# Which engine copies out the first chunk of transposes in the bias attention

**Profiler page.** One profiled execution on the slowest core, in us unless ns is written; L12 is line 12 of the kernel. 1 busy time (PEld: TensorE's weight loads), 2 busy tenths in 40 slices (PEclk: granted clock), 3 DMA queues, 4 the chain that ended last, 5 costly groups with the idle time before them and its releaser, 6 DMA issues. The chain is left out here.

```text
span 1827.4 us, 35195 instructions
## 1 busy us (share of the span) xinstructions
PE 1737.2 (95%) x11897; PEld 941.2 (52%) x11897; DVE 1235.7 (68%) x3009; ACT 1112.9 (61%) x2607; POOL 612.8 (34%) x955
## 2 busy tenths in 40 slices
PE   6799999999988899999999999999999999999888
PEld 3333333333334456666666666666666666666543
DVE  6888888888637666666666666666666666666564
ACT  5448888888863366566566566566566666666422
POOL 6613332333332233333333333333333333333311
PEclk9779999999999999999999999999999999999999
DMA  4501111111101100000000000000000000000011
GB/s 126 159 2 46 42 37 39 46 45 34 31 28 43 43 11 13 24 13 13 24 13 13 24 13 13 24 13 12 25 12 13 24 13 13 24 13 13 20 41 41
DMA packets 57152, 54.62 MB, mean 30 GB/s; under 512 B 7570, under 2 KB 50354, under 8 KB 56982
## 3 DMA queue, kind: packets, MB, share of 16 engines
q1 hardware_dynamic: 56566, 51.18, 9.7%
q10 hardware_dynamic: 416, 1.25, 0.2%
HBM read 36.84 MB, written 11.56 MB: 26 GB/s over the span
## 5 line engine op out<-in xcount | busy, mean ns | idle before, releaser
L1542 POOL TENSOR_SCALAR room<-room,b_rden 128x256 f32<-128x256 f32 (+7 forms) x512 | 374.9, 745 | 721.4 <-DVE b_rden L1630 721.4
L1576 ACT ACTIVATE room<-room,b_neg_max 128x256 f32<-128x256 f32 (+7 forms) x512 | 393.9, 772 | 246.9 <-DVE b_neg_max L1623 246.9
L1623 DVE CUSTOM_DVE_ANT_0 room<-ps,band 128x256 f32<-128x256 f32 (+7 forms) x512 | 359.9, 754 | 151.3 <-PE ps L1731 106.0
L734 DVE TENSOR_REDUCE row_max<-ps 128x1 f32<-128x512 f32 (+2 forms) x576 | 357.5, 683 | 48.0 <-PE ps L794 45.6
L696 ACT ACTIVATE probs<-ps 128x512 f32<-128x512 f32 (+3 forms) x768 | 317.1, 508 | 54.3 <-PE ps L816 46.5
L1740 PE MATMUL ps<-identf,room 128*128 128x128 f32 x2304 | 316.1, 280 | 11.4 <-ACT pair_qk L1566 1.8
L1740 PEld LDWEIGHTS ps<-identf,room 128*128 128x128 f32 x2304 | 252.8, 141 | 108.8 <-issue 56.5
L1731 PE MATMUL ps<-pair_qk 64*128 64x512 f32 (+3 forms) x1536 | 292.6, 506 | 2.8 <-DVE b_neg_max L1623 2.8
L1640 DVE COPY probsT<-ps 128x256 f32<-128x256 f32 (+2 forms) x256 | 137.0, 540 | 106.1 <-PE ps L1740 106.1
L794 PE MATMUL ps<-stack 64*128 64x128 bf16 (+2 forms) x1280 | 179.0, 274 | 8.3 <-issue 6.8
L1731 PEld LDWEIGHTS ps<-pair_qk 64*128 64x128 f32 x1536 | 130.2, 187 | 100.9 <-issue 87.6
(11 more groups left out here) (181 smaller groups left out, 1932.6 us busy)
## 6 DMA issues: line engine op xcount, KB each, us to landing
band<-bias_rows_dram SPq DMA_DIRECT2D x64, 128.0 KB, 2.1
stack<-qk_parts_dram SPq DMA_DIRECT2D x64, 96.0 KB
qk_parts_dram<-room SPq DMA_DIRECT2D x6, 768.0 KB, 4.7
stack<-qk_parts_dram SPq DMA_DIRECT2D x64, 64.0 KB
bias_rows_dram<-bias_rows_once_dram SPq DMA_DIRECT2D x16, 192.0 KB, 3.7
w_pair<-L_attn_b_Wq SPq DMA_DIRECT2D x33, 64.0 KB, 1.9
w_pair<-L_attn_b_Wk SPq DMA_DIRECT2D x33, 64.0 KB, 2.0
w_pair<-L_attn_b_Wv SPq DMA_DIRECT2D x33, 64.0 KB, 1.9
```

The lines of the kernel that those rows point to most:

```text
L734: dve.reduce_max(dst, src, AX.X).then_inc(p1_max, 1)
L1542: pool.tensor_scalar(p, p, rden[:, slot, k, h:h + 1], 1.0, ALU.mult, ALU.mult).then_inc(norm_done, 1)
L1576: act.activation(p, p, ACT.Exp, bias=mneg[:, slot, k, h:h + 1], scale=-1.0, accum_out=den[:, slot, k, h:h + 1]).then_inc(exp_done, 1)
L1623: dve.tensor_tensor_reduce(out=sc[slot][:, h, lo:lo + w], in0=psS[h][:, lo:lo + w], in1=band[par][:, h, T - w:T], scale=1.0, scalar=-LOW, ...
```

**Old kernel.**

| | before |
|---|---|
| Median time of three runs | 1830.61 us |
| Profiled execution: time, span | 1829.18 us, 1827.4 us |
| PE busy | 1737.2 us (95%) |
| DVE busy | 1235.7 us (68%) |
| ACT busy | 1112.9 us (61%) |
| POOL busy | 612.8 us (34%) |
| PE, transposes of probabilities (L1740) | 316.1 us |
| DVE, copies of chunks (L1640) | 137.0 us into probsT and 79.8 us into room |
| ACT, copies of chunks into probsT (L1587) | 95.1 us |

**Computes.**

```
q, k, v = (x @ Wq), (x @ Wk), (x @ Wv)        # 16 heads of 64
logits = einsum('bhqd,bhkd->bhqk', q, k)      # 1024 x 1024 for each head
logits = (logits + causal + pos_bias(rel_pos_bias)) / 64
probs = softmax(logits)
out = einsum('bhqk,bhkd->bhqd', probs, v)
x = x + out @ Wo + bo
```

**Change tried.**

`VECTOR_FIRST` says for each of the five steps whether VectorE copies out the first chunk. With it VectorE takes chunks 0, 2 and 4 and ScalarE 1, 3 and 5 in the first four steps; the last step stays ScalarE, VectorE. The numbers of chunks stay at 12 for VectorE and 10 for ScalarE in an iteration. The exponentials that ScalarE mixes among its copies move along, so that they stand behind its first copy as before.

```diff
 JOBS_AT = [(1,), (2,), (), (OUT, 3, 4), (0, 5, OUT + 1)]
 EXPS_FIRST = [2, 1, 3, 2, 0]
+VECTOR_FIRST = [1, 1, 1, 1, 0]
...
 def on_vector(c):
     s = max(g for g in range(GROUPS) if CHUNKS_BEFORE[g] <= c)
-    return (c - CHUNKS_BEFORE[s]) % 2 == 1 or c - CHUNKS_BEFORE[s] == 4 < 5 == len(CHUNKS[s])
+    return (c - CHUNKS_BEFORE[s]) % 2 != VECTOR_FIRST[s]
...
                     for at in range(len(CHUNKS[s])):
                         if not on_vector(CHUNKS_BEFORE[s] + at):
                             evac(i, s, at, ring(i, "chunk", CHUNKS_BEFORE[s] + at, first, ahead)[0])
-                        if EXPS_FIRST[s] + at < len(nxt):
-                            exponent(*nxt[EXPS_FIRST[s] + at])
+                        later = EXPS_FIRST[s] + at - VECTOR_FIRST[s]
+                        if EXPS_FIRST[s] <= later < len(nxt):
+                            exponent(*nxt[later])
```

**Forecast.** TensorE, busy 99.32 of 100 us, was taken to bound the bias attention. Losses of 0.03 us in the third step and 0.01 to 0.02 in the fourth, 1.4 us over 32 iterations, gave 1832 us, range 1826 to 1839.

**After the run.** The kernel needs nearly the same time, 0.15% more.

The changed kernel takes 1832.49 us (median of 18 runs, 1831.47 to 1834.94), the kernel before 1830.60 us in as many runs beside it. The ratio is 1.0015, with a 95% interval of 1.0008 to 1.0022. The profiled execution took 1831.51 us, with a span of 1829.8 us.

What follows compares the result with a forecast made beforehand.

Steps and rivals of the forecast that it cites:

- The frame: Bias attention: TensorE bounds it, no work is removed, so only the moments at which ring banks come free can count.
- waits for job copies: All steps: these waits stay, as ScalarE still does the job copies first; no size given.
- earlier reciprocals: End of two steps: reciprocals come earlier, but TensorE does not wait for GpSimd; no size given.
- the sum behind it: Third step 0.03 us, fourth 0.01 to 0.02, in all 0.045 an iteration, 1.4 us more over 32 iterations.
- VectorE reacts 0.07 us sooner: Chunk copies: VectorE starts about 0.07 us sooner after its chunk than ScalarE, against a copy 0.08 us longer.
- 0.01 to 0.02: Fourth step: the last chunk, waiting for the third chunk's copy, now VectorE's, loses 0.01 to 0.02 us an iteration.
- The third step was put at 0.03 us: Third step, fourth chunk's wait for the first: VectorE's copy ends at 1202.10 where ScalarE's ended at 1202.07, 0.03 us lost.
- The second step had been said to have no wait that could change: Second step: no chunk wait to shorten, so no time was put down for it.
- The first step was put at nothing: First step: no chunk wait to shorten, so no gain or loss was put down.
- The rival that the forecast named for a slower end: Third, fourth, perhaps second step: 0.16 to 0.24 us an iteration, about 1837 us; slower by over 0.2% had chance 0.33.

**Why the time came out as forecast, and which steps of the sum were wrong.**

**The main cause.** The transposes of a step run through a ring of three PSUM banks, so the fourth chunk waits for the first chunk's copy out and the sixth for the third's. The change gave these copies to VectorE, which takes longer for the same columns: 0.56 us against 0.48 for 384 columns, 0.69 against 0.58 for 512. TensorE, which bounds the stage, lost 0.08 us in the fourth step and 0.06 in the second, and gained 0.04 in the first: 0.10 us in each of 32 iterations, 34.22 against 34.32 us. When just the two awaited copies, the third of the fourth step and the first of the second, went back to ScalarE, in exchange for a neighbour each (the orders V, A, A, V, V, A and A, V, V, A, V, with A for ScalarE and V for VectorE), both steps fell to their old lengths, 2.54 and 2.45 us, and the kernel took 1827.27 us (0.9988 of the kernel before, 0.9979 to 0.9997), where the change had taken 1832.49 (1.0015).

**The frame held.** The forecast was that nothing but the moments at which banks come free could move the time, that waits for job copies would stay, and that earlier reciprocals would not matter. It gave 1832 us, 1.4 us more than before; 1832.49 us was measured, 1.9 more, with an interval of 1.5 to 4.0, and the iterations of the traces give 3.2. So the forecast time lies near the measured one, but the sum behind it is less than half of what the traces show. Cutting the third chunk's copy in the fourth step into three made this awaited copy 0.13 us longer, every iteration 0.13 us longer (34.44 against 34.32 us) and the kernel 1836.74 us. The same cut on the fifth chunk's copy, which no transpose of the step awaits, left it at 1831.92 us, though VectorE had the same extra work and a reciprocal behind it.

**The step that failed: VectorE reacts 0.07 us sooner.** The forecast took 0.07 us off VectorE's extra 0.08, since its copy of the second chunk started 0.32 us behind ScalarE's of the first, where three transposes seemed to take 3 x 0.13 = 0.39 us. The 0.13 was the mean of a row of 16 transposes, 2.18 us, which holds two hold-ups. Undisturbed transposes come 0.11 us apart, three take 0.33, and nothing is left of the lead: in the fourth step the copy starts 0.59 us behind its chunk's first load on either engine. So the fourth step lost the full 0.08 us, where 0.01 to 0.02 had been put down.

**The third step was put at 0.03 us and lost nothing.** The forecast let VectorE start as soon as it had copied the sums and end 0.03 us behind ScalarE's old copy. In fact the sums' copy ends at 1202.83 and VectorE's chunk copy starts at 1202.88, 0.59 us into the step as ScalarE's did, and the fourth chunk starts the full 0.08 us later, as its recorded wait grew from 0.15 to 0.23 us. But before the change the fifth chunk had been held up as well, until 0.06 us behind the end of VectorE's copy of the second chunk, and this hold-up went away. The step's last load stands 1.80 us in, both times.

**The second step had been said to have no wait that could change.** It had one that its row hides. In narrow cuts of the timeline before the change, the last load of its third chunk starts at 1194.78 and the first of its fourth at 1194.99, 0.21 us later where 0.11 is the undisturbed distance, and 0.06 behind ScalarE's first copy (1194.34 + 0.59). After the change it is 0.27 us, from 1196.01 to 1196.28, and again 0.06 behind the first copy, now VectorE's (1195.53 + 0.69). That copy is 0.10 us longer and starts 0.04 sooner, which makes the 0.06. These are the rows of before and of after:

```profile
1194.34 0.59 ACT L1587 COPY room<-ps 128x512 f32<-128x512 f32 x1
1194.78 0.14 PEld L1740 LDWEIGHTS ps<-identf,room 128*128 128x128 f32 x1
1194.99 0.20 PEld L1740 LDWEIGHTS ps<-identf,room 128*128 128x128 f32 x2
```
```profile
1195.53 0.69 DVE L1642 COPY room<-ps 128x512 f32<-128x512 f32 x1
1196.01 0.14 PEld L1742 LDWEIGHTS ps<-identf,room 128*128 128x128 f32 x1
1196.28 0.20 PEld L1742 LDWEIGHTS ps<-identf,room 128*128 128x128 f32 x2
```

**The first step was put at nothing and gained 0.04 us.** It too had a hidden hold-up: ScalarE's first chunk copy had stood behind two exponentials and a job copy, and the fourth chunk's load at 1222.74 came 0.20 us behind the load ahead of it and 0.06 behind the end of that copy (1222.11 + 0.57). VectorE was free, its longer copy ends at 1223.83, and the fourth chunk's load at 1224.02 comes the undisturbed 0.11 us behind the one ahead of it. These are the rows of before and of after:

```profile
1222.11 0.57 ACT L1587 COPY room<-ps 128x512 f32<-128x512 f32 x1
1222.54 0.14 PEld L1740 LDWEIGHTS ps<-identf,room 128*128 128x128 f32 x1
1222.74 0.20 PEld L1740 LDWEIGHTS ps<-identf,room 128*128 128x128 f32 x2
```
```profile
1223.14 0.69 DVE L1642 COPY room<-ps 128x512 f32<-128x512 f32 x1 [0.47 <-PE ps L1742]
1223.91 0.14 PEld L1742 LDWEIGHTS ps<-identf,room 128*128 128x128 f32 x1
1224.02 0.25 PEld L1742 LDWEIGHTS ps<-identf,room 128*128 128x128 f32 x2
```

With the second and fourth step put back and this one left as changed, it kept its 2.58 us, an iteration took 34.18 us, and the kernel 1828.06 us against 1829.98 for the kernel before (ratio 0.9992, 0.9983 to 1.0001).

So the total, 0.045 us an iteration forecast and 0.10 found, was off by no more than that because errors partly cancelled, which is luck: 0.065 too little in the fourth step and 0.06 in the second, against 0.03 and 0.04 too much in the third and first. The rival that the forecast named for a slower end had VectorE without an earlier start, both waits longer by 0.08 us and perhaps a new wait in the second step, about 1837 us. It was right about the start and about a loss in the second step, though that wait was not new but had grown; it missed that the third step was already bound by such a copy and that the first would gain.

On the two engines' lengths: the Trainium skill, "VectorE: DVE Perf Modes", section "The TRN2 errata", gives 120 cycles plus the columns at 0.96 GHz for a VectorE copy out of PSUM and 172 plus the columns at 1.2 GHz for ScalarE, which makes estimates of 525 and 463 ns for 384 columns. The trace agrees on which is longer; its rows show 558 and 477 ns, so that the difference is 0.08 us rather than 0.06, and it is the measured one that TensorE paid.

**What to carry to other kernels.**

Where two engines empty a ring of PSUM banks, look for the copy whose bank is awaited soonest, and give just that copy to the engine that will have finished it first, counting its length and what stands ahead of it: ScalarE's shorter copy was the better one in the second and fourth step, and VectorE's longer but earlier one in the first; a copy that nothing awaits can take longer for free. Alternating the engines evenly is no aim in itself: the irregular orders V, A, A, V, V, A and A, V, V, A, V in two steps were faster than the change's regular ones. Don't derive a reaction time from the mean of a merged row of instructions, but cut the timeline so finely that single instructions show, as a row hides hold-ups of about 0.1 us and names no releaser for them.

**What the runs showed of the hardware.**

- From the end of a copy to the first weight load that waits for its bank it is 0.05 to 0.06 us, whether ScalarE or VectorE copied (ScalarE's from 1202.07 to 1202.12, VectorE's from 1202.47 to 1202.53 and from 1196.22 to 1196.28).
- After a hold-up of about 0.1 us or more the first two transpose loads come 0.06 us apart (a row of two such loads of 0.14 us lasts 0.20), and the others 0.11 (0.25), so each such hold-up gives about 0.05 us back. In the third step two short hold-ups before and one longer one after ended at the same time.
- Cutting a 384-column VectorE copy into three of 128 columns costs only 0.13 us, 0.69 against 0.56.
